# A decoder of twelve stages: bf16 mask rows, own PSUM banks for a stage's first group, the context turned inside the first attention

## The chip, the core and the metric

The kernel is one program on one core of a Trainium2 chip. It works with five engines that run side by side and meet only by semaphores: TensorE (PE in the profile; PEld is its loading of weights), VectorE (DVE), ScalarE (ACT), GpSimd (POOL) and SyncE (SP), which issues the transfers. The metric is the device time of one execution, in microseconds, lower is better.

## The reference

The input x is 64 sequences of 64 tokens with 128 features. Twelve blocks are added to it one after another, each on a norm of x. The change touches three softmax attentions and what stands between them:

```python
x = x + _L0_attn_ref(_layernorm(x), w_qkv, w_proj, b_proj)            # 16 heads of 8, causal
x = x + _L0_xattn_ref(_layernorm(x), ctx_1024, ctx_1024, Wq, ...)     # rotary tables, keys/values from ctx
x = x + _L0_ffn_ref(...)
x = x + _L1_attn_ref(...)                                             # decay (linear) attention
x = x + _L1_xattn_ref(_layernorm(x), ctx_1024, ctx_1024, mask, W_o)   # no projections of q, k, v
```

The last of them uses the normed x as queries and the context as keys and values, heads cut by columns, with a mask over keys:

```python
logits = jnp.einsum('bihu,bjhu->bhij', q, k) / jnp.sqrt(U)
bias = (1.0 - mask)[:, None, None, :] * 10000.0
weights = jax.nn.softmax(logits - bias, axis=-1)
attended = jnp.einsum('bhij,bjhu->bihu', weights, v).reshape(B, S, D)
return attended @ W_o
```

Seven more blocks follow, which the change leaves as they are but for one wait each on three engines in the first of them.

## The kernel before

All of x stays in SBUF, as 8 groups (NG) of 512 tokens; a group is 4 tiles (NT) of 128 tokens, or 8 sequences. Each stage is a block of its own, with an instruction list for every engine written out by hand; at a stage's end all engines meet at a barrier. Nothing is scheduled by a planner: the order in the code is the order on the engine.

`softmax_attention` builds three stages: self0 (kind SELF, causal), cross0 (ROPE, with rotary tables) and cross1 (PLAIN, without projections). Each works in 32 score steps i = 4 g + j, one for a tile of two sequences with all 16 heads. What step i needs:

- keys as a block matrix, made by GpSimd (`blocks`, L492), a product of 128x1024;
- `scores(i)` on TensorE: four matmuls of queries against that (L319), and in self0 and cross1 four more that add the mask to the same banks: the causal one from a bf16 table (L326), or in cross1 the rows of the mask (L329, `e.first` against `kmr(g)`, both f32). `kmr(g)` is the group's 512 mask values spread by a transfer over all 128 partitions (L239), and made into a bias by GpSimd (`masks`, L498);
- `front(i)` on VectorE: the maximum (L563) and its subtraction (L565), then `exps(i)` on ScalarE (L430), `turn_p(i)` on TensorE (L338), `copy_p(i)` on ScalarE (L436), `heads(i)` on TensorE (L352), `back(i)` on VectorE (L573, L575).

Beside the steps of group g the work for its neighbours is done, all of it through one PSUM bank, number 7, in an order that `misc_order` counts out: the transpose of the next group's norm (`turn`, L258, copied at L412), keys and queries (L251), values in two halves (L267, copied by VectorE at L555), the transpose of the previous group's output (`turn_out`, L154), its projection (L163) and the residual (L587). Each user of bank 7 waits until the one before has been copied out. The norm of a group is statistics on VectorE (L666, L672), the root on GpSimd (L680, L682) and the scaling on GpSimd (L706), two groups ahead.

Before a stage's first score step group 0 has to go through all of that, one thing after the other, and nothing covers it. On ScalarE the copy of the transposed group g+1 stands ahead of the exponential of the group's first step in self0 and cross1.

Between self0 and cross0 `turn_context` is a stage of its own: TensorE transposes the 8 groups of the context (L154) and ScalarE and VectorE copy them in turn (L4171, L4177). The context itself and the weights of the first stages are loaded by SyncE during self0. Ahead of cross1 a prefetch of later weights (L4196) is issued on the same SyncE queue that then carries the mask. `decay_attention`, the stage ahead of it, has 8 steps for each group; in the fifth the next group's norm is transposed (L756) and in the sixth copied (L761), but for the last group, which has no next.

## Time and profile before

| | |
|---|---|
| time, median of 3 runs | 3084.35 us (3076.04 to 3090.86) |
| the profiled execution, its span | 3088.41 us, 3086.5 us |
| TensorE busy, its weight loads | 2630.4 us (85%), 1848.2 us (60%) |
| VectorE, ScalarE, GpSimd busy | 1935.9 (63%), 1305.9 (42%), 1444.3 us (47%) |
| self0, from 7.8 to 196.8 us | 189.0 us, TensorE busy 166.22 |
| turning the context, to 205.7 | 8.9 us, TensorE busy 6.57 |
| cross0, up to about 415.4 | 209.7 us |
| decay attention, 676.0 to 1084.2 | 408.2 us, TensorE busy 402.61 |
| cross1, 1085.0 to 1278.4 | 193.4 us, TensorE busy 168.96 |

Busy times are an average over twelve stages with different limits. The three attentions have to be read inside: the stretches of steady work, where one engine is nearly always busy, and the few microseconds at a stage's start and end, where a chain runs from engine to engine. A row "[0.62 <-DVE arena L555]" says that the engine stood idle for 0.62 us before this instruction, until VectorE's instruction of line 555 was done. Matmuls are pipelined: how long one holds TensorE is read from its start to the start of the next line, not from its duration.

### The profile page before, as it was taken

The numbers are of one execution on the slowest core, as the hardware profiler recorded it, in microseconds if no ns is written. First come the engines' busy times: TensorE is split into PE (matmuls) and PEld (weight loads), VectorE is DVE, ScalarE is ACT, GpSimd is POOL, SyncE is SP. The second block draws the span as 40 slices with busy tenths as digits, with TensorE's granted clock in tenths as the row PEclk, the third lists the DMA queues.
The fourth block names the chain that finished last, engine by engine and source line by source line (L and its number), as shares of the span: only waits on it lengthen the run. The fifth ranks groups of instructions, "written<-read, shape, count | busy, mean of one in ns | idle before, by whom it ended". The sixth has DMA issues, their size and how long they took to land. (4 is left out here: it accounts for less than half of the span.)

```text
span 3086.5 us, 73053 instructions
## 1 busy us (share of the span) xinstructions
PE 2630.4 (85%) x28145; PEld 1848.2 (60%) x28145; DVE 1935.9 (63%) x4362; ACT 1305.9 (42%) x2205; POOL 1444.3 (47%) x1591
## 2 busy tenths in 40 slices
PE   7988849999999979886788888687787999899895
PEld 4655538987777746655233333254456888788784
DVE  4757771137676657543499999945665667776533
ACT  3533344431111134322566566343343666666553
POOL 5636732233122056154488888754473123322655
PEclk9989969999999989799799999997887999999998
DMA  9200005630000010035122222100000000000575
GB/s 331 93 1 2 1 8 166 173 101 3 3 3 2 3 57 15 1 94 170 49 66 69 70 72 65 52 1 1 5 2 8 6 8 20 12 9 26 164 217 153
DMA packets 116936, 177.68 MB, mean 58 GB/s; under 512 B 33264, under 2 KB 78576, under 8 KB 115952
## 3 DMA queue, kind: packets, MB, share of 16 engines
q1 hardware_dynamic: 101648, 156.46, 16.7%
q0 software_dynamic: 7168, 14.78, 1.4%
q8 instruction: 226, 3.70, 0.5%
q10 hardware_dynamic: 7776, 1.77, 0.3%
q14 instruction: 118, 0.97, 0.1%
HBM read 150.53 MB, written 38.40 MB: 61 GB/s over the span
## 5 line engine op out<-in xcount | busy, mean ns | idle before, releaser
L3214 POOL TENSOR_TENSOR arena<-arena 128x512 f32<-128x512 f32 x256 | 321.1, 1272 | 64.2 <-DVE arena L3306 55.4
L680 POOL TENSOR_SCALAR arena<-arena 128x4 f32<-128x4 f32 x95 | 21.9, 230 | 693.3 <-DVE arena L672 654.4
L3306 DVE TENSOR_TENSOR_SCAN arena<-ps,arena 128x512 f32<-128x512 f32 x256 | 312.9, 1222 | 31.0 <-ACT ps L3149 28.5
L2996 PE MATMUL ps<-arena,const_w 128*128 128x512 f32 x512 | 274.5, 621 | 16.3 <-DVE arena L3314 15.2
L163 PEld LDWEIGHTS ps<-L_attn_w,arena 128*128 128x128 f32 x1920 | 233.6, 194 | 51.9 <-issue 34.5
L163 PE MATMUL ps<-L_attn_w,arena 128*128 128x128 f32 x1920 | 251.9, 282 | 9.2 <-ACT arena L3079 4.7
L3149 ACT ACTIVATE ps<-arena,aneg 128x504 f32<-128x504 f32 x256 | 166.6, 677 | 62.4 <-DVE arena L3306 61.7
L2041 ACT ACTIVATE arena<-ps,L_attn_w 128x512 f32<-128x512 f32 x64 | 44.0, 687 | 331.6 <-PE ps L1975 331.6
L3314 DVE TENSOR_TENSOR arena<-arena,ps 128x512 f32<-128x512 f32 x256 | 170.8, 667 | 0.0
L436 ACT ACTIVATE arena<-ps 128x1024 f32<-128x1024 f32 x96 | 98.4, 1025 | 150.7 <-PE ps L338 150.7
L163 PE MATMUL ps<-L_attn_w,ct_all 128*128 128x128 f32 x1024 | 138.7, 287 | 24.8 <-DVE arena L2708 11.6
L1975 PE MATMUL ps<-arena,L_attn_w 128*128 128x512 f32 x336 | 159.2, 610 | 0.0
L2996 PEld LDWEIGHTS ps<-arena,const_w 128*128 128x128 f32 x512 | 93.6, 194 | 105.5 <-DVE arena L3314 69.2
L2221 POOL DMA_INDIRECT pair_in<-arena x64 | 64.1, 1001 | 183.9 <-DVE arena L2735 138.6
L163 PEld LDWEIGHTS ps<-L_attn_w,ct_all 128*128 128x128 f32 x1024 | 126.1, 197 | 34.8 <-DVE arena L2708 12.8
L430 ACT ACTIVATE arena<-arena 128x1024 f32<-128x1024 f32 x96 | 101.3, 1055 | 105.9 <-DVE arena L565 105.8
L492 POOL TENSOR_TENSOR arena<-arena,const_w 128x1024 f32<-128x1024 f32 x64 | 121.3, 1898 | 40.7 <-PE ps L326 34.5
L1195 DVE SCALAR_TENSOR_TENSOR arena<-ps,arena 128x64 f32 x108 | 30.7, 284 | 168.5 <-PE ps L981 159.3
L338 PE MATMUL ps<-const_w,arena 128*128 128x128 f32 x768 | 107.7, 285 | 21.2 <-ACT arena L430 21.1
L706 POOL TENSOR_SCALAR arena<-x_all,arena 128x128 f32<-128x128 f32 x156 | 122.2, 797 | 7.2 <-POOL arena L682 6.5
L352 PEld LDWEIGHTS ps<-arena 128*64 128x64 f32 x3072 | 99.5, 138 | 41.6 <-ACT arena L436 19.7
L565 DVE TENSOR_TENSOR arena<-ps,arena 128x1024 f32<-128x1024 f32 x96 | 117.6, 1225 | 3.3
(585 smaller groups left out, 6461.8 us busy)
## 6 DMA issues: line engine op xcount, KB each, us to landing
arena<-b_rows SPq DMA_DIRECT2D x128, 256.0 KB, 3.1
arena<-zone_w SPq DMA_DIRECT2D x54, 512.0 KB, 3.6
pair_in<-pair_free SPq DMA_DIRECT2D x1, 17680.0 KB, 77.3
ct_all<-pair_w SPq DMA_DIRECT2D x30, 578.0 KB
arena<-rt SPq DMA_DIRECT2D x24, 384.0 KB, 3.3
arena<-pair_w SPq DMA_DIRECT2D x10, 578.0 KB
arena<-pair_in SPq DMA_DIRECT2D x40, 130.0 KB
arena<-ctx SPq DMA_DIRECT2D x16, 256.0 KB, 4.1
```

What stands on the lines that cost most here:

```text
L163: ins = pe.matmul(out, src[:, j * P:(j + 1) * P], w, start=(i == 0), stop=(bias is None and i == len(chunks) - 1))
L338: ins = pe.transpose(e.bank(0, 2)[:, hp * P:(hp + 1) * P], sc(i)[:, hp * P:(hp + 1) * P], e.ident)
L430: a.activation(sc(i), sc(i), ACT.Exp, scale=scale).then_inc(s["p_ready"], 1)
L492: p_.tensor_tensor(kbd(i), repeat(k(g)[:, j * P:(j + 1) * P], HH), spread(e.hmask8, P), ALU.mult).then_inc(s["kbd_done"], 1)
L565: v.tensor_tensor(tiles(sc(i), H), s3, spread(mx, S), ALU.subtract).then_inc(s["s_sub"], 1)
L706: q.tensor_scalar(self.dst(g)[:, j * self.step:j * self.step + D], self.src(g)[:, j * D:(j + 1) * D], mv[:, 2 * j:2 * j + 1], rs[:, NT + j ...
L1975: pe.matmul(e.bank(i), W(w)[:, col], xnT(g), start=True, stop=True).then_inc(s["qkg_mm"], 1)
L2996: pe.matmul(acc(c), e.ident, hc(m, c), start=(k == 0), stop=(k == N - 1)).then_inc(s["acc_mm"], 1)
L3149: a.activation(tiles(at(i), NB)[:, :, 1:S], tiles(delta(g, c), NB)[:, :, 1:S], ACT.Exp, scale=e.aneg[:, c * N + k:c * N + k + 1]).then_inc ...
L3214: q.tensor_tensor(bu(m, c), du(g, c), bs(m), ALU.mult).then_inc(s["bu_done"], 1)
L3306: v.tensor_tensor_scan(hs(m, c), at(2 * m + c), bu(m, c), 0.0, ALU.mult, ALU.add).then_inc(s["hs_done"], 1)
L3314: v.tensor_tensor(hc(m, c), hs(m, c), cbank(m), ALU.mult).then_inc(s["hc_done"], 1)
```

## The change

It does four things.

1. *Mask rows in bf16.* The mask is loaded once at the start (64 sequences in 64 partitions). In self0 GpSimd makes the bias of it and cuts it into three bf16 parts whose sum is the f32 value (`mask_parts`). In cross1 VectorE zeroes `km_all`, and SyncE writes the three parts of a group into three rows of each half of it, 6 transfers for a group instead of one. The mask's four matmuls take the bf16 selector `e.three` (ones in three rows) against these rows. `masks` on GpSimd is gone.
2. *Own banks for group 0.* In a stage's first group keys, queries and the second half of the values go to banks that nothing else uses yet, and wait for no copy of one another. In self0 and cross1 the first score step stands ahead of the value products on TensorE, and on VectorE the first maximum and subtraction stand ahead of the copies of the values and of the statistics of group 1. In cross0 the order on VectorE stays.
3. *The context is turned in self0*: one group of transposes in the fourth step of every group on TensorE, its copy on ScalarE. The stage `turn_context` is gone.
4. *Group 0's norm is made a stage earlier*: for cross0 in self0 (statistics at step 12, root at 16, scaling at 20, transpose at 27), for cross1 in the last group of the decay attention. Both find it in `e.firstT` and start without it.

The diff, cut to its core:

```diff
-            k = g - 1 if step in ("ot", "y") else g + 1
-            if 0 <= k < NG:
+            k = g - 1 if step in ("ot", "y") else g if step in ("ctx", "next") else g + 1
+            if 0 <= k < NG and (step != "next" or g == NEXT):
...
+NEXT = 6
+SELF = {"banks": {"k": 0, "q": 1, "v1": 6}, "before": ["turn", "k", "q"], "slots": ["turn", "k", "q", "v0", "v1", "ot", "y", "ctx", "next"]}
+ROPE = {"banks": {"k": 0, "kr": 1, "q": 2, "qr": 3, "v1": 6}, "before": ["k", "kr", "q", "qr"], "slots": ["k", "kr", "turn", "q", "qr", "v0", "v1", "ot", "y"]}
+PLAIN = {"banks": {"v1": 6}, "before": [], "slots": ["turn", "v0", "v1", "ot", "y"]}
...
+    ready = 0 if kind is SELF else 1
+    at = lambda step, g: e.bank(kind["banks"].get(step, 7) if g == 0 else 7)
...
+            q_b, k = q, e.CT
+            q = xnT = lambda g: e.firstT if g < ready else q_b(g)
+            km_all = room.take(GT).bitcast(BF16)
+            kmr = lambda g: km_all[:, (g % 2) * GT:(g % 2 + 1) * GT]
...
+                sp.wait_ge(s["m_zero"], 1)
                 for g in range(NG):
                     if g >= 2:
                         sp.wait_ge(s["s_mm"], NT * (g - 1))
-                    sp.dma_start(kmr(g), mask[g * NB:(g + 1) * NB, :].rearrange("b k -> (b k)").partition_broadcast(P)
-                                 ).then_inc(s[("m_in0", "m_in1")[g % 2]], 16)
+                    for h in range(2):
+                        for i in range(3):
+                            sp.dma_start(kmr(g)[h * S + i:h * S + i + 1, :],
+                                         e.mask_parts[g * NB:(g + 1) * NB, i * S:(i + 1) * S]
+                                         ).then_inc(s[("m_in0", "m_in1")[g % 2]], 16)
...
-                if use[step, g] >= 1:
+                if rope and step == "v1" and g == 0:
+                    pe.wait_ge(s["b_cp"], 1)
+                elif use[step, g] >= 1 and not (g == 0 and (ready or step in kind["banks"]) and step in kind["before"] + ["v0", "v1"]):
                     pe.wait_ge(s["misc_cp"], use[step, g])
-                return e.bank(7)
+                return at(step, g)
 
...
+            def context(g):
+                bank7("ctx", g)
+                if g == 0:
+                    pe.wait_ge(e.late["ctx"], 16 * NG)
+                transpose_group(pe, e, e.bank(7), e.ctx_in[:, g * GT:(g + 1) * GT]).then_inc(s["misc_mm"], 1)
+
+            def turn_next():
+                bank7("next", NEXT)
+                pe.wait_ge(s["nx_xn"], NT)
+                transpose_group(pe, e, e.bank(7), e.firstN).then_inc(s["misc_mm"], 1)
...
+                if j == 0 and kind is PLAIN:
+                    pe.wait_ge(s[("m_in0", "m_in1")[g % 2]], 96 * (g // 2 + 1))
...
-                            ins = pe.matmul(tile(b2, h), e.first[rows, :], repeat(kmr(g)[rows, t:t + S], HH),
+                            ins = pe.matmul(tile(b2, h), e.three[rows, :], repeat(kmr(g)[rows, t:t + S], HH),
...
+            if not rope:
+                scores(0)
             values("v0", 0)
             values("v1", 0)
             if rope:
-                pe.wait_ge(s["b_cp"], 1)
-            scores(0)
+                scores(0)
...
+                if j == 3 and kind is SELF:
+                    context(g)
...
+                if i == NT * NEXT + 3 and kind is SELF:
+                    turn_next()
...
-            def masks(g):
-                if kind is PLAIN and g < NG:
-                    p_.wait_ge(s[("m_in0", "m_in1")[g % 2]], 16 * (g // 2 + 1))
-                    p_.tensor_scalar(kmr(g), kmr(g), -1.0, 10000.0 * float(HD) ** 0.5, ALU.add,
-                                     ALU.mult).then_inc(s["m_done"], 1)
-
-            normed(0)
+            def mask_parts():
+                own = Chain(p_, s["m_own"])
+                part = lambda i: e.mask_parts[:, i * S:(i + 1) * S]
+                p_.wait_ge(e.late["mask"], 16)
+                own.step(p_.tensor_scalar(e.mask_rest, e.mask_rest, -1.0, 10000.0 * float(HD) ** 0.5, ALU.add, ALU.mult))
+                for i in range(2):
+                    own.step(p_.tensor_copy(part(i), e.mask_rest))
+                    own.step(p_.tensor_tensor(e.mask_rest, e.mask_rest, part(i), ALU.subtract))
+                own.step(p_.tensor_copy(part(2), e.mask_rest))
+
+            if not ready:
+                normed(0)
             if rope:
                 rotated(0, k(0), 0)
+            blocks(0)
+            if rope:
                 rotated(0, q(0), 1)
...
+                if kind is SELF and i == NT * (NEXT - 3):
+                    mask_parts()
+                if kind is SELF and i == NT * (NEXT - 2):
+                    nxt.rstd(p_, s, 0, 0, 1e-5)
+                if kind is SELF and i == NT * (NEXT - 1):
+                    p_.wait_ge(s["ah_rstd"], 1)
+                    nxt.scale(p_, s["nx_xn"], 0, e.firstN, nxt.rs(0))
...
+            if kind is PLAIN:
+                v.memset(km_all, 0.0).then_inc(s["m_zero"], 1)
+            if rope:
+                take_values("v0", 0)
+                take_values("v1", 0)
+            if rope:
+                stats(1)
...
+                if i == 0 and not rope:
+                    take_values("v0", 0)
+                    take_values("v1", 0)
+                    stats(1)
...
-                if c == 4 and g + 1 < NG:
+                if c == 4:
                     pe.wait_ge(s["v_done"], k + 2)
-                    ln.turn(pe, g + 1)
+                    if g + 1 < NG:
+                        ln.turn(pe, g + 1)
+                    else:
+                        pe.wait_ge(s["nx_xn"], NT)
+                        transpose_group(pe, e, e.bank(3), e.firstN).then_inc(s["nx_tr"], 1)
...
+            ahead.rstd(q, s, 0, 0, 1e-5)
+            q.wait_ge(s["ah_rstd"], 1)
+            ahead.scale(q, s["nx_xn"], 0, e.firstN, ahead.rs(0))
...
+    sp.dma_start(e.mask_rest, e.mask_rows).then_inc(e.late["mask"], 16)
...
-def turn_context(nc, e):
-
-    with block_of(nc, "turn_context", "c_mm c_cp") as (block, s):
-        @block.sync
-        def _(sp):
-            sp.wait_ge(e.late["others"], 16 * (len(e.blobs) - 2))
-
-        @block.tensor
-        def _(pe):
-            pe.wait_ge(e.late["ctx"], 16 * NG)
-            for g in range(NG):
-                transpose_group(pe, e, e.bank(g), e.ctx_in[:, g * GT:(g + 1) * GT]).then_inc(s["c_mm"], 1)
-
-        @block.scalar
-        def _(a):
-            for g in range(0, NG, 2):
-                a.wait_ge(s["c_mm"], g + 1)
-                a.activation(e.CT(g), e.bank(g), ACT.Copy).then_inc(s["c_cp"], 1)
-
-        @block.vector
-        def _(v):
-            for g in range(1, NG, 2):
-                v.wait_ge(s["c_mm"], g + 1)
-                v.tensor_copy(e.CT(g), e.bank(g)).then_inc(s["c_cp"], 1)
+            v.tensor_copy(e.three, e.first)
 
 
 def clear(nc, e, *parts):
```

Three places are shown below as they stand in the queues. A name in brackets is the semaphore waited for, under the name of the block that first had it (all read self0_2_...); ps is PSUM, arena the shared SBUF space.

TensorE from the end of self0 to the first scores of cross0. Before:

```order
L52 UNCONDITIONAL_BRANCH
L4161 UNCONDITIONAL_BRANCH [waits barrier_Pool_Activation_PE_DVE_SP_release]
L154 MATMUL ps<-const_w,arena 128x128 [waits late_ctx]
L154 MATMUL ps<-const_w,arena 128x128 x31
L52 UNCONDITIONAL_BRANCH
L242 UNCONDITIONAL_BRANCH [waits barrier_Pool_Activation_PE_DVE_SP_release]
L357 MATMUL ps<-L_xattn_w 128x128
L358 MATMUL ps<-L_xattn_w,const_w 128x128
L251 MATMUL ps<-ct_all,L_xattn_w 128x512
L251 MATMUL ps<-ct_all,L_xattn_w 128x512 [waits self0_2_misc_cp]
L258 MATMUL ps<-const_w,arena 128x128 [waits self0_2_ln_xn,self0_2_misc_cp]
L258 MATMUL ps<-const_w,arena 128x128 [waits self0_2_ln_xn] x3
```

and with the change:

```order
L52 UNCONDITIONAL_BRANCH
L254 UNCONDITIONAL_BRANCH [waits barrier_Pool_Activation_PE_DVE_SP_release]
L385 MATMUL ps<-L_xattn_w 128x128
L386 MATMUL ps<-L_xattn_w,const_w 128x128
L265 MATMUL ps<-ct_all,L_xattn_w 128x512 x2
L265 MATMUL ps<-first_t,L_xattn_w 128x512 x2
L282 MATMUL ps<-L_xattn_w,ct_all 64x128 x8
L282 MATMUL ps<-L_xattn_w,ct_all 64x128 [waits self0_2_b_cp]
L282 MATMUL ps<-L_xattn_w,ct_all 64x128 x7
L345 MATMUL ps<-arena 64x512 [waits self0_2_rope_done,self0_2_kbd_done]
```

The 32 transposes and one of the two barriers are gone, as are the transposes of group 0's norm, and the projections and values follow each other with one wait, on the copy of the bias row.

TensorE from the start of cross1 to the first transpose of probabilities. Before:

```order
L258 MATMUL ps<-const_w,arena 128x128 [waits self0_2_ln_xn] x4
L267 MATMUL ps<-const_w,ct_all 64x128 [waits self0_2_misc_cp]
L267 MATMUL ps<-const_w,ct_all 64x128 x7
L267 MATMUL ps<-const_w,ct_all 64x128 [waits self0_2_misc_cp]
L267 MATMUL ps<-const_w,ct_all 64x128 x7
L319 MATMUL ps<-arena 64x512 [waits self0_2_m_done,self0_2_misc_cp,self0_2_kbd_done]
L319 MATMUL ps<-arena 64x512 x3
L329 MATMUL ps<-arena,const_w 64x512 x4
L319 MATMUL ps<-arena 64x512 [waits self0_2_kbd_done]
L319 MATMUL ps<-arena 64x512 x3
L329 MATMUL ps<-arena,const_w 64x512 x4
L258 MATMUL ps<-const_w,arena 128x128 [waits self0_2_ln_xn,self0_2_misc_cp]
```

and with the change:

```order
L345 MATMUL ps<-arena,first_t 64x512 [waits self0_2_kbd_done]
L345 MATMUL ps<-arena,first_t 64x512 x3
L357 MATMUL ps<-arena,three 64x512 [waits self0_2_m_in0]
L357 MATMUL ps<-arena,three 64x512 x3
L282 MATMUL ps<-const_w,ct_all 64x128 x16
L345 MATMUL ps<-arena,first_t 64x512 [waits self0_2_kbd_done]
L345 MATMUL ps<-arena,first_t 64x512 x3
L357 MATMUL ps<-arena,three 64x512 x4
L272 MATMUL ps<-const_w,arena 128x128 [waits self0_2_ln_xn,self0_2_misc_cp]
L272 MATMUL ps<-const_w,arena 128x128 [waits self0_2_ln_xn] x3
L366 MATMUL ps<-const_w,arena 128x128 [waits self0_2_p_ready]
```

The first score step moved ahead of the values and now holds a wait on the mask's transfer (m_in0) in its middle; the transposes of group 0's norm are gone.

VectorE at the start of self0. Before:

```order
L555 TENSOR_TENSOR arena<-ps,const_w 128x32x16 [waits self0_2_misc_mm] x2
L666 BN_STATS arena<-x_all 128x6 [waits late_x1]
L666 BN_STATS arena<-x_all 128x6 x3
L672 BN_AGGR arena<-arena 128x2 [waits setup_1_loaded]
L672 BN_AGGR arena<-arena 128x2 x3
L563 TENSOR_REDUCE arena<-ps 128x16 [waits self0_2_s_mm]
L565 TENSOR_TENSOR arena<-ps,arena 128x1024 [waits self0_2_s_max]
```

and with the change:

```order
L611 TENSOR_REDUCE arena<-ps 128x16 [waits self0_2_s_mm]
L613 TENSOR_TENSOR arena<-ps,arena 128x1024 [waits self0_2_s_max]
L603 TENSOR_TENSOR arena<-ps,const_w 128x32x16 [waits self0_2_misc_mm] x2
L726 BN_STATS arena<-x_all 128x6 [waits late_x1]
L726 BN_STATS arena<-x_all 128x6 x3
L732 BN_AGGR arena<-arena 128x2 [waits setup_1_loaded]
L732 BN_AGGR arena<-arena 128x2 x3
```

The first reduce and subtract moved ahead of the two copies of values (x2), and so ahead of the statistics of group 1.

## Rows read from the trace of the kernel before

**Rows 1.** Busy by stretch, cross1's steady part: stretch, length, busy of each engine (x instructions), clock, DMA.

```profile
1110.00:1265.00 155.00, 146.60 (x1998) 94.15 (x1996) 109.97 (x232) 68.69 (x72) 90.47 (x83) 0.98 0.04 12
```

**Rows 2.** Timeline of TensorE, cross1: start us, us, engine, line, [idle before <-releaser].

```profile
1187.05 1.04 PE L329 MATMUL ps<-arena,const_w 64*64 64x512 f32 x8
1188.02 1.16 PE L163 MATMUL ps<-L_xattn_w,arena 128*128 128x128 f32 x8
...
1195.40 1.09 PE L338 MATMUL ps<-const_w,arena 128*128 128x128 f32 x8 [0.65 <-ACT arena L430]
...
1205.77 0.66 PE L154 MATMUL ps<-const_w,arena 128*128 128x128 f32 x4 [0.62 <-DVE arena L555]
1206.26 1.09 PE L338 MATMUL ps<-const_w,arena 128*128 128x128 f32 x8
```

**Rows 3.** Timeline of TensorE, self0.

```profile
104.81 0.40 PE L326 MATMUL ps<-half 64*64 64x512 bf16 x4
...
105.13 1.09 PE L267 MATMUL ps<-L_attn_w,arena 128*64 128x128 f32 x16
```

**Rows 4.** Timeline of VectorE, cross1.

```profile
1200.38 0.69 DVE L555 TENSOR_TENSOR arena<-ps,const_w 128x512 f32<-128x512 f32 x1 [2.60 <-PE ps L267]
...
1205.03 0.68 DVE L555 TENSOR_TENSOR arena<-ps,const_w 128x512 f32<-128x512 f32 x1
```

**Rows 5.** Timeline of VectorE, residual additions, cross1.

```profile
1231.50 0.69 DVE L587 TENSOR_TENSOR x_all<-ps,x_all 128x512 f32<-128x512 f32 x1 [1.76 <-PE ps L163]
...
1251.89 0.69 DVE L587 TENSOR_TENSOR x_all<-ps,x_all 128x512 f32<-128x512 f32 x1 [1.44 <-PE ps L163]
...
1268.06 0.68 DVE L587 TENSOR_TENSOR x_all<-ps,x_all 128x512 f32<-128x512 f32 x1
```

**Rows 6.** Timeline of VectorE, residual additions, self0.

```profile
172.54 0.69 DVE L587 TENSOR_TENSOR x_all<-ps,x_all 128x512 f32<-128x512 f32 x1 [1.02 <-PE ps L163]
...
187.32 0.68 DVE L587 TENSOR_TENSOR x_all<-ps,x_all 128x512 f32<-128x512 f32 x1
```

**Rows 7.** DMA issue (size, us to landing), then the timeline of cross1's start.

```profile
L_attn_w<-L_xattn SPq DMA_DIRECT2D x1, 3204.0 KB, 10.3
...
1096.00 0.62 POOL L498 TENSOR_SCALAR arena<-arena 128x512 f32<-128x512 f32 x1 [3.86 <-DMA arena<-mask]
...
1098.84 0.87 DVE L666 BATCH_NORM_STATS2 arena<-x_all 128x6 f32<-128x128 f32 x4
...
1109.15 1.97 PE L338 MATMUL ps<-const_w,arena 128*128 128x128 f32 x8 [3.06 <-ACT arena L430]
```

**Rows 8.** Timeline of VectorE, from self0's end to cross0's start.

```profile
196.07 0.69 DVE L587 TENSOR_TENSOR x_all<-ps,x_all 128x512 f32<-128x512 f32 x1 [3.58 <-PE ps L163]
...
205.72 0.88 DVE L666 BATCH_NORM_STATS2 arena<-x_all 128x6 f32<-128x128 f32 x4 [0.72 <-PEq L55]
```

**Rows 9.** Timeline of cross0's start, then busy by stretch as in rows 1.

```profile
226.31 1.23 DVE L563 TENSOR_REDUCE arena<-ps 128x16 f32<-128x1024 f32 x1
...
231.67 0.66 PE L258 MATMUL ps<-const_w,arena 128*128 128x128 f32 x4
...
210.00:226.00 16.00, 11.89 (x50) 5.42 (x52) 4.54 (x11) 0.60 (x1) 8.48 (x9) 0.50 0.00 1
228.00:232.00 4.00, 3.15 (x15) 1.59 (x15) 2.68 (x4) 1.32 (x2) 4.00 (x5) 1.00 0.00 0
```

**Rows 10.** Timeline of self0's start.

```profile
18.05 2.04 PE L251 MATMUL ps<-arena,L_attn_w 128*128 128x512 f32 x2 [0.78 <-ACT arena L412]
...
23.55 1.97 PE L267 MATMUL ps<-L_attn_w,arena 128*64 128x128 f32 x16 [0.79 <-DVE arena L555]
...
26.18 0.86 DVE L666 BATCH_NORM_STATS2 arena<-x_all 128x6 f32<-128x128 f32 x4
...
27.91 1.23 DVE L563 TENSOR_REDUCE arena<-ps 128x16 f32<-128x1024 f32 x1 [0.45 <-PE ps L326]
```

**Rows 11.** Timeline of TensorE, decay attention.

```profile
961.17 0.66 PE L756 MATMUL ps<-const_w,arena 128*128 128x128 f32 x4 [0.16 <-DVE arena L2082]
```

115 lines of the change are left out of this document (66 added, 49 removed).

## The prediction

> **What bounds the kernel now.** The stages run one after another, so what a stage saves comes off the end unless it is lost inside the stage. I therefore read, in this order, the stretches by stage, then the order of one engine inside a stage, then who waits for whom there. In the last attention of the three that the change edits (I call it cross1; self0 is the first and cross0 the one with rotary tables) TensorE is busy for 146.6 us of 155 at a granted clock of 0.98, VectorE for 110 [rows 1]: TensorE's queue is the bound, and its few waits show what comes next. Each group of four score steps has two of them, 0.65 us for ScalarE's exponential ahead of a transpose, and 0.62 us for VectorE's copy of the values ahead of the transpose of the output [rows 2]. At the stage starts the picture is another: one chain passes through all engines, TensorE at half clock (granted 0.50 between 210 and 226 us, 1.00 from 228 on) [rows 9].
>
> **The mask product in bf16 (cross1).** A score step adds the mask by four matmuls of 512 columns. In f32 they hold TensorE from 1187.05 to 1188.02, 0.97 us until the next line starts [rows 2]; the causal mask of self0 has the same form in bf16 and takes 104.81 to 105.13, 0.32 us [rows 3]. That is 0.65 us less on each of 32 steps, 20.8 us of TensorE's time. Three of a group's four lie on its path: 1.95 us. The fourth does not. From the second half of the values to the output's transpose VectorE has its own chain (copy of values at 1200.38, statistics, a reciprocal, a whole reduce and subtract, next copy of values at 1205.03 for 0.68 us) [rows 4], 5.4 us that the mask does not touch, and TensorE already waits 0.62 us for its end [rows 2]. With a shorter score step it gets there sooner and waits 0.62 + 0.65 = 1.27 us. The 0.65 us wait for the exponential stays as it is: the copy of the transposed norm stands ahead of the exponential on ScalarE, and both start from a matmul that the same score step precedes. So 1.95 us a group, for groups 1 to 5: 9.7 us. Group 6 has no statistics, VectorE's chain is 1.2 us shorter, most of the four count: 20.39 us between two residual additions [rows 5] become 18.1, 2.3 us less. The last group has neither values nor statistics and is bound by a loop through all engines, 16.17 us [rows 5]; self0's last group, whose mask is bf16 already, takes 14.78 [rows 6]. Cross1 keeps a second statistics step there, so I take 1.2 of the 1.4 us. Group 0 has one step at half clock (1.3 us) and two more with one loss of 0.65, 1.9 us. The sum is 15.1 us. GpSimd's step on the mask goes too, but GpSimd isn't waited for.
>
> A page of the Trainium skill would make this much less. "TensorE: Matmul & The Clock Gate", section Part 3 on packing small matmuls, says that matmuls on different tiles of the array run at once, so four would last hardly longer than one; then only the difference of one would be saved. The 0.97 against 0.32 us speak against it.
>
> **The start of cross1.** The norm and transpose of group 0 leave it. One would expect a gain. But the scores of group 0 now stand ahead of both value products, and in the middle of them TensorE waits for the mask. The mask's transfer is issued right behind the prefetch of 3204 KB, which takes 10.3 us to land [rows 7]; before, GpSimd got the mask at 1096.00, with the values being made meanwhile. The new transfers are tiny, but they are issued after the same prefetch on the same queue, and I let them land at the same time. Then: mask products end at 1096.7, two value products at half clock 1.97 us each [rows 10] to 1100.6, copy 0.7, statistics of group 1 at 1101.2 instead of 1098.84 [rows 7]. Everything later hangs on it, since ScalarE copies the transposed group 1 before its first exponential. GpSimd's fill of ones (0.5 us, with handoffs 0.8) is out of that way now, so the first transpose of probabilities starts 1.6 us later than 1109.15 [rows 7]: +1.6 us, an expected loss. Bounds: -4.2 if the small transfers land early, +3 if each of the 6 needs its own time.
>
> **Turning the context.** The separate stage between self0 and cross0 reaches from 196.76 (end of the last residual) to 205.72 [rows 8]. One boundary between stages remains, which took 0.7 us: -8.2 us. The 8 groups of transposes go into self0, behind the heads of the fourth step. TensorE moves on 0.49 us after such a group starts (1205.77 to 1206.26) [rows 2], ScalarE's copy lies in its idle time, and bank 7 has just been freed by the residual. TensorE bounds self0 as well: 8 x 0.49 = +3.9 us. Lower bound 0, if all of it fell into waits; upper bound 8 x 0.66 = 5.3.
>
> **Norms made ahead.** For cross0 they are made in self0: statistics and scaling fall on VectorE and GpSimd beside TensorE, the transpose costs 0.5 us. For cross1 the decay stage pays one transpose, 0.66 us and the 0.16 us wait ahead of it [rows 11], +0.8 us. The six small operations that split the mask run on GpSimd in self0, where it idles; if that cover were gone they would cost some 2 us once (an estimate). The cast of the selector in setup is 0.2 us.
>
> **The start of cross0.** Before, first scores reach VectorE at 226.31, 20.6 us after the stage's 205.72 [rows 8, 9]. Now four projections, each in a bank of its own, and both value products follow one another without a wait. TensorE begins at half clock, and with about 5 us of unbroken work I expect it to rise, as it rose after the unbroken stretch before 228 [rows 9]. The chain is then: keys 3.0 us, rotated keys 5.1, VectorE 5.9, GpSimd's sum 7.2 and block matrix 9.1, rotated queries 10.4, statistics of group 1 done at 11.7, scores read from 11.7 on. That is 8.9 us sooner; transposing group 1 (231.67 before) [rows 9] comes 8.7 us sooner. With half clock throughout it is 5.0. I take 8.0.
>
> **The start of self0.** Keys and queries no longer wait for each other's copy. But statistics of group 1 are now behind the first scores on VectorE. Before they began at 26.18, at the end of the second value product's copy [rows 10]. Now: both projections end at 19.3 (18.05 plus 2.04 less the 0.78 us wait [rows 10]), query copy to 20.0, scores at half clock 2.4 us as now (from the end of the values at 25.5 to 27.91 [rows 10]), two value products to 26.3, a copy, statistics at 27.0. Group 1's transpose and the keys behind it come 0.8 us later: +0.8. Bounds: -1 to +1.5.
>
> **Sum.** +0.2 +0.8 +3.9 +0.5 (self0) -8.2 -8.0 (cross0) +0.8 (decay) +1.6 -15.1 (cross1) = -23.5 us. The profiled execution took 3088.4 us with a span of 3086.5; it lies 4.1 us above the median of the runs shown, 3084.35. So 3064.9 for it, 3060.9 for the median: I predict 3061. Less than 0.5% (15.4 us) can't be told from no change here.
>
> **Rivals.**
> - *The shorter score step frees less.* If VectorE's chain or the loop through ScalarE takes back half of the steady gain (5 of 9.7 us), the clock at cross0's start stays at half (3 us), and the context costs its upper bound (1.4 us), the sum is -14: 3070. For it: VectorE is busy 71% of the time [rows 1] and is waited for already [rows 2]. Against it: self0's last group runs at 14.78 us with the bf16 form [rows 6].
> - *The mask lands early.* On one queue a small transfer may be done before a large one issued ahead of it. Then cross1's first chain starts 5.8 us sooner than I forecast: 3055. Against it: the present mask, issued behind the prefetch, was 10 us under way. The Trainium skill, "DMA: Bandwidth & Descriptors", section Queues, rings and completion order, says that completion isn't first in, first out per issuing engine, though every DMA engine takes its descriptors in order; by the second half of this the trace agrees.
> - *The clock gives way (slower than before).* TensorE would wait longer at a time in cross1 (1.27 us a group where it waits 0.62). If this let the clock fall to its lower level in a third of cross1's steady work (146.6 less 18.9 = 127.7 us [rows 1]), that third takes twice its 42.6 us: 3104. It decides from 23.5 us of such work on. For it: the clock was at 0.50 from 210 to 226 with TensorE busy 11.9 us of 16 [rows 9]. Against it: those waits were denser, and the clock held 0.98 through waits of 0.65 us [rows 1, 2]. The Trainium skill, "TensorE: Matmul & The Clock Gate", section A second HAM failure mode, warns that frequent short idling between groups of matmuls makes the clock swing; no stretch of this trace's steady parts shows it.
>
> **How the numbers follow.** Forecast 0.60 (3054 to 3068), less gain 0.24, early mask 0.12, clock 0.04. The range takes in the two nearer rivals and the spread of runs: 3047 to 3076. Faster by over 0.5% means under 3069: all of the forecast and early mask, and a tenth of the lesser gain, 0.74; same 0.22; slower 0.04.
>
> **What would show it.** In the changed profile: mask products start to next line in 0.3 us; 19.2 us between residual additions in cross1 with a wait of 1.2 to 1.3 us ahead of the output's transpose; some 21.0 us in self0; TensorE waiting for the mask's transfer until 10 us after the prefetch was issued; cross0's first reduce 11 to 15 us after its stage begins. The forecast is wrong if the wait for VectorE grows past 1.3 us, if cross1's first transpose of probabilities is not later relative to its stage, or if self0's groups grow by more than 0.6 us.

## The result and the profile after

| | before | changed |
|---|---|---|
| time, median | 3086.7 us, 4 runs | 3064.6 us, 4 runs (3062.2 to 3067.9) |
| ratio, 95% interval | | 0.9934 [0.9906, 0.9963] |
| the same, measured again beside other kernels | 3089.5 us, 7 runs | 3066.6 us, 0.9924 [0.9902, 0.9945] |
| profiled execution, span | 3088.41 us, 3086.5 us | 3062.19 us, 3060.1 us |

The change is faster by 22 us; forecast were 23.5, 3061 us of 3047 to 3076. Line numbers move: the bf16 mask product, L329 before, is L357 now, the transpose of probabilities L366, scores L345, residual L635, statistics L726. The columns of all rows below are those of the rows ahead of the prediction.

Cross1's steady part first, TensorE in one group of the changed kernel, to be read against [rows 2]:

```profile
1159.49 1.09 PE L366 MATMUL ps<-const_w,arena 128*128 128x128 f32 x8 [0.65 <-ACT arena L462]
...
1165.64 0.40 PE L357 MATMUL ps<-arena,three 64*64 64x512 bf16 x4
1165.96 1.09 PE L282 MATMUL ps<-const_w,ct_all 128*64 128x128 f32 x16
...
1169.21 0.66 PE L154 MATMUL ps<-const_w,arena 128*128 128x128 f32 x4 [1.26 <-DVE arena L603]
```

The mask products hold TensorE for 0.32 us instead of 0.97. The wait for ScalarE is still 0.65 us, the one for VectorE's copy of values has doubled from 0.62 to 1.26. The same part by stretch and the residual additions on VectorE [rows 1, 5]:

```profile
1110.00:1240.00 130.00, 116.29 (x1742) 82.40 (x1742) 105.13 (x221) 63.78 (x68) 83.77 (x74) 1.00 0.01 2
```

```profile
1211.58 0.69 DVE L635 TENSOR_TENSOR x_all<-ps,x_all 128x512 f32<-128x512 f32 x1 [1.12 <-PE ps L163]
1229.62 0.69 DVE L635 TENSOR_TENSOR x_all<-ps,x_all 128x512 f32<-128x512 f32 x1 [1.02 <-PE ps L163]
1245.15 0.68 DVE L635 TENSOR_TENSOR x_all<-ps,x_all 128x512 f32<-128x512 f32 x1
1255.14 0.69 DVE L635 TENSOR_TENSOR x_all<-ps,x_all 128x512 f32<-128x512 f32 x1 [4.03 <-PE ps L163]
```

TensorE is busy 89% of the time where it was 95%: part of the saved work became waiting. The four intervals up to 1211.58 are 19.21 us each (21.15 before); 18.04 (20.39) and 15.53 (16.17) follow.

The start of cross1, all engines [rows 7]. The last residual addition of the stage before begins at 1073.36:

```profile
1073.36 0.69 DVE L2184 TENSOR_TENSOR x_all<-ps,x_all 128x512 f32<-128x512 f32 x1 [7.50 <-PE ps L163]
...
1076.37 8.65 SPq L250 DMA_DIRECT2D arena<-mask_parts  x12
...
1086.28 0.64 PE L357 MATMUL ps<-arena,three 64*64 64x512 bf16 x4 [6.64 <-DMA arena<-mask_parts]
...
1091.19 0.86 DVE L726 BATCH_NORM_STATS2 arena<-x_all 128x6 f32<-128x128 f32 x4
...
1098.41 1.28 ACT L462 ACT_TABLE_LOAD   x1
...
1100.81 1.97 PE L366 MATMUL ps<-const_w,arena 128*128 128x128 f32 x8 [3.06 <-ACT arena L462]
```

TensorE waits 6.64 us for a mask of 1 KB a transfer; everything behind it is late. And cross0's start, TensorE, with VectorE's first reduce, then the clock (the third number from the end of a stretch's row is the granted one) [rows 8, 9]:

```profile
201.47 0.77 PE L385 MATMUL ps<-L_xattn_w 128*128 128x128 f32 x2 [1.69 <-PEq L55]
...
212.14 1.09 PE L345 MATMUL ps<-arena 64*64 64x512 f32 x8 [1.52 <-POOL arena L519]
213.91 1.91 PE L345 MATMUL ps<-arena 64*64 64x512 f32 x8 [0.67 <-POOL arena L530]
...
220.52 0.66 PE L272 MATMUL ps<-const_w,arena 128*128 128x128 f32 x4
```

```profile
213.29 1.22 DVE L611 TENSOR_REDUCE arena<-ps 128x16 f32<-128x1024 f32 x1 [0.59 <-PE ps L345]
```

```profile
205.00:208.00 3.00, 3.00 (x5) 1.15 (x5) 1.50 (x2) 0.00 (x0) 0.47 (x1) 0.63 0.00 0
208.00:211.00 3.00, 2.62 (x34) 1.73 (x32) 2.09 (x4) 0.00 (x0) 2.92 (x3) 1.00 0.01 3
...
213.00:216.00 3.00, 2.33 (x13) 0.49 (x10) 2.45 (x2) 0.19 (x1) 2.74 (x6) 0.67 0.00 0
```

The last addition of self0 begins at 199.81, so the context's stage has gone. The projections run without a pause, the clock goes from 0.50 to 1.00 during them, and in this execution it gives way again behind the waits of 1.52 and 0.67 us.

### The profile page after: what moved, and what is told of

It reads as the page before. It is cut to its first block and busy times, and to the rows that moved or that the text cites. A ratio compares the mean times of both kernels' runs of the same rounds, so it can differ in the third digit from the quotient of the medians.

```text
span 3060.1 us, 72797 instructions
## 1 busy us (share of the span) xinstructions
PE 2595.7 (85%) x28017; PEld 1835.5 (60%) x28017; DVE 1931.9 (63%) x4360; ACT 1306.9 (43%) x2209; POOL 1440.3 (47%) x1589
## 3 DMA queue, kind: packets, MB, share of 16 engines
q0 software_dynamic: 7168, 14.78, 1.4%
## 5 line engine op out<-in xcount | busy, mean ns | idle before, releaser
L611 DVE TENSOR_REDUCE arena<-ps 128x16 f32<-128x1024 f32 x96 | 116.4, 1212 | 23.3 <-PE ps L354 12.1
L366 PE MATMUL ps<-const_w,arena 128*128 128x128 f32 x768 | 106.4, 283 | 23.0 <-ACT arena L462 22.7
```

The source lines that it names most:

```text
L366: ins = pe.transpose(e.bank(0, 2)[:, hp * P:(hp + 1) * P], sc(i)[:, hp * P:(hp + 1) * P], e.ident)
L611: v.tensor_reduce(mx, s3, AX.X, ALU.max).then_inc(s["s_max"], 1)
```

## The experiments

The kernels named in the expectations are the changed one with an edit. Medians, and the ratio to the kernel before on the same chip. The ratio is taken from all runs, so it need not be that of two medians:

| run | edit | median, us | ratio, 95% interval |
|---|---|---|---|
| f32_mask | mask product in f32 | 3079.4 | 0.9971 [0.9958, 0.9983] |
| values_first | order at cross1's start | 3057.6 | 0.9906 [0.9889, 0.9922] |
| mask_first | prefetch behind the mask | 3061.2 | 0.9917 [0.9900, 0.9933] |
| ctx_stage | context in its own stage | 3067.0 | 0.9930 [0.9914, 0.9947] |
| after_again | none | 3066.6 | 0.9924 [0.9902, 0.9945] |
| stats_first | statistics ahead of a copy | 3048.2 | 0.9866 [0.9849, 0.9882] |
| exp_first | first exponential ahead of a copy | 3064.3 | 0.9906 [0.9881, 0.9932] |
| one_bank | one bank for keys, queries | 3074.5, one run | |
| hold_clock | products without use | 3059.6, one run | |
| f32_stats | f32_mask and stats_first | 3065.4, one run | |
| all_four | four of them together | 3030.2 | 0.9804 [0.9785, 0.9823] |

### The mask product, and who takes back the fourth (f32_mask, stats_first, f32_stats)

```diff
-                            sp.dma_start(kmr(g)[h * S + i:h * S + i + 1, :],
-                                         e.mask_parts[g * NB:(g + 1) * NB, i * S:(i + 1) * S]
+                        sp.dma_start(kmr(g)[h * S:h * S + 1, :],
+                                     e.mask_rest[g * NB:(g + 1) * NB, :]
...
-                            ins = pe.matmul(tile(b2, h), e.three[rows, :], repeat(kmr(g)[rows, t:t + S], HH),
+                            ins = pe.matmul(tile(b2, h), e.first[rows, :], repeat(kmr(g)[rows, t:t + S], HH),
```

> The changed kernel with one part undone: in the last attention the mask goes to TensorE in f32 (one f32 row and the f32 selector instead of three bf16 rows and the bf16 selector; 2 transfers a group instead of 6, and GpSimd in self0 does only the first of its six mask steps). My theory (a group's four f32 mask products cost 4 x 0.65 us, of which the wait for VectorE gives back one): intervals between residual additions of cross1 go from 19.21 back to 21.15 us, the wait ahead of the output's transpose from 1.26 to 0.62, the last group from 9.99 to about 9.6 plus its mask, the group before from 15.53 to about 16.2; the stage some 14 us longer, all else alike: 3078 us. Rival, the gain came from the fewer GpSimd steps or the way the mask arrives and not from the product: intervals stay near 19.2 and the time near 3065.

Residual additions of f32_mask on VectorE in cross1, and TensorE ahead of the output's transpose:

```profile
1201.28 0.69 DVE L630 TENSOR_TENSOR x_all<-ps,x_all 128x512 f32<-128x512 f32 x1 [1.77 <-PE ps L163]
1222.41 0.69 DVE L630 TENSOR_TENSOR x_all<-ps,x_all 128x512 f32<-128x512 f32 x1 [1.76 <-PE ps L163]
1242.81 0.69 DVE L630 TENSOR_TENSOR x_all<-ps,x_all 128x512 f32<-128x512 f32 x1 [1.44 <-PE ps L163]
1258.98 0.68 DVE L630 TENSOR_TENSOR x_all<-ps,x_all 128x512 f32<-128x512 f32 x1
```

```profile
1154.41 0.66 PE L154 MATMUL ps<-const_w,arena 128*128 128x128 f32 x4 [0.62 <-DVE arena L598]
```

21.13, 20.40 and 16.17 us, the intervals of the kernel before, and its wait of 0.62. So the type of the product makes 1.93, 2.36 and 0.64 us a group, and neither the transfers nor GpSimd's fewer steps do, since neither goes back to what it was; the kernel takes some 13 us more. The rival falls. The final interval does not go back with the type: it was 9.60 us before, 9.99 with the change, 9.93 here. From the last addition of the decay stage to the first transpose of probabilities it took 27.59 us against 27.45 (1100.41 less 1072.82; 1100.81 less 1073.36), with 2 transfers a group instead of 6. That is no proof that their number costs nothing: the first mask product starts 12.31 us behind the last addition (1085.13) where it was 12.92, so 0.6 us sooner, and at the lower clock it is itself longer in f32.

```diff
                     if not rope:
-                        take_values("v0", g + 1)
                         if g + 2 < NG:
                             stats(g + 2)
+                        take_values("v0", g + 1)
```

> The changed kernel with one swap on VectorE, in the two attentions without rotary tables: the statistics of group g+2 stand ahead of the copy of the first half of the values instead of behind it, where VectorE was idle 1.81 us (cross1) and 3.21 us (self0). My theory (VectorE's chain from that copy to the copy of the second half holds the transpose of the output, and took back one of the four mask savings): the wait ahead of the output's transpose goes from 1.26 us to nearly nothing, intervals in cross1 from 19.21 to about 18.0 and in self0 from 20.89 to about 19.7, for six groups of each: 14 us less than the changed kernel, 3051 us. Rival, the loop of scores, exponential and transposes, or GpSimd's norm that starts from these statistics, sets the group's length: less than 3 us.

TensorE of stats_first at the place of the 1.26 us, then its residual additions:

```profile
1135.47 0.66 PE L154 MATMUL ps<-const_w,arena 128*128 128x128 f32 x4
```

```profile
1139.43 0.69 DVE L635 TENSOR_TENSOR x_all<-ps,x_all 128x512 f32<-128x512 f32 x1 [1.03 <-PE ps L163]
1157.47 0.69 DVE L635 TENSOR_TENSOR x_all<-ps,x_all 128x512 f32<-128x512 f32 x1 [1.02 <-PE ps L163]
```

The wait is gone, the interval is 18.04 us, and self0's went from 20.89 to 19.73 (126.97 to 146.70). The kernel takes 18 us less than the changed one, where 14 were expected. In the traces, too, cross1's last addition comes 18.0 us sooner (1237.14 instead of 1255.14). Four intervals of each stage make 9.3 of them, and the way to the first residual, in which the swaps of groups 0 and 1 lie, 3.6 in self0 (67.79 instead of 71.36) and 2.0 in cross1 (59.38 us behind the last addition of the stage before instead of 61.36). That is 14.9. The other 3 us lie between cross0 and cross1 and in two intervals of self0, 21.61 and 8.75 us in the changed kernel's trace, where the swap changes nothing or one execution differs from the next. That VectorE's chain made the wait is shown.

> The changed kernel with the f32 mask of the run f32_mask and the order of statistics of the run stats_first together, to see how many of a group's four mask products count once VectorE's chain is out of the way. My theory (it was this chain that took back the fourth): cross1's intervals come to about 20.5 us, 2.4 to 2.6 above the 18.04 of the run stats_first, where the two f32 and bf16 kernels with the old order differ by 1.93. Rival, something else than VectorE's chain takes the fourth, so that the difference stays 1.93: 19.97 us.

f32_stats, residual additions in cross1:

```profile
1149.11 0.69 DVE L630 TENSOR_TENSOR x_all<-ps,x_all 128x512 f32<-128x512 f32 x1 [1.45 <-PE ps L163]
1169.50 0.69 DVE L630 TENSOR_TENSOR x_all<-ps,x_all 128x512 f32<-128x512 f32 x1 [1.44 <-PE ps L163]
```

20.39 us, 2.35 above the bf16 kernel with the same order. A little under the 2.4 expected, but not the 1.93 of the rival: with the chain moved, 0.42 of the fourth product's 0.65 us counts. What takes the other 0.23 is not shown. The swap is worth 0.75 us a group with the f32 mask (21.14 to 20.39) and 1.17 with the bf16 one.

### The start of cross1 (values_first, mask_first, exp_first)

```diff
-            if not rope:
+            if kind is SELF:
                 scores(0)
             values("v0", 0)
             values("v1", 0)
-            if rope:
+            if kind is not SELF:
                 scores(0)
...
-            if rope:
+            if kind is not SELF:
                 take_values("v0", 0)
                 take_values("v1", 0)
                 stats(1)
```

> The changed kernel with another order at the start of cross1 alone: both value products of group 0 stand ahead of its scores on TensorE, and on VectorE both copies of values and the statistics of group 1 ahead of the first reduce, as they did before the change. My theory (the statistics of group 1 stood behind the wait for the mask's transfer, and that chain sets the first transpose of probabilities): the transfer lands at the same place, but the norm of group 1 is ready by then; the first transpose of probabilities comes 27.45 less 7 = about 20 us after the last residual addition of the stage before, and the kernel takes about 7 us less, 3058 us. Rival, the chain from the mask's landing through reduce, table load and exponential binds alone: 2 us less, 3063 us.

values_first, VectorE and TensorE:

```profile
1077.64 0.86 DVE L725 BATCH_NORM_STATS2 arena<-x_all 128x6 f32<-128x128 f32 x4
...
1085.75 0.64 PE L357 MATMUL ps<-arena,three 64*64 64x512 bf16 x4 [7.69 <-DMA arena<-mask_parts]
...
1092.62 1.97 PE L366 MATMUL ps<-const_w,arena 128*128 128x128 f32 x8 [3.06 <-ACT arena L462]
```

The mask lands where it did (13.08 us behind the last addition at 1072.67; 12.92 before this edit), the statistics of group 1 no longer wait for it, and the first transpose of probabilities comes at 19.95 instead of 27.45 us. That is 7.5 us there, and 6 to 9 in the kernel's time, by the ratio of the unedited one in its two sets of runs.

```diff
-            prefetch(nc, e, "L3_xattn")
...
+                    if g == 1:
+                        sb, dram = e.late_blobs["L3_xattn"]
+                        sp.dma_start(sb, dram).then_inc(e.late["L3_xattn"], 16)
```

> The changed kernel with the prefetch of L3_xattn's weights moved from ahead of cross1 to behind the mask transfers of its first two groups, on the same queue. My theory (the mask's small transfers wait behind the prefetch of 3204 KB): TensorE gets the mask of group 0 about 3.5 us sooner (6.6 us of waiting become about 3), the first transpose of probabilities comes 3.5 us sooner, and the small boundary of the prefetch's own stage goes too: 3061 us. Rival, the twelve issues of 0.72 us each set the landing and not the prefetch: less than 1 us, 3065 us.

mask_first, the same place:

```profile
1074.04 0.69 DVE L2187 TENSOR_TENSOR x_all<-ps,x_all 128x512 f32<-128x512 f32 x1 [9.04 <-PE ps L163]
...
1081.83 0.64 PE L360 MATMUL ps<-arena,three 64*64 64x512 bf16 x4 [2.56 <-DMA arena<-mask_parts]
...
1096.09 1.97 PE L369 MATMUL ps<-const_w,arena 128*128 128x128 f32 x8 [3.06 <-ACT arena L465]
```

The wait for the mask falls from 6.64 to 2.56 us, the mask product comes 7.79 us behind the last addition instead of 12.92, and the first transpose of probabilities at 22.05. So the transfers did stand behind the prefetch of 3204 KB; my 3.5 us were too few, 5.4 came. Some 0.7 of them are due to an earlier issue, as the prefetch's own small stage is gone too: the first mask transfer is issued 2.3 us behind the last addition (1076.31) instead of 3.0 (1076.37). What is left is the issuing: six of them take 4.3 us of SyncE's queue (8.64 us for twelve). The Trainium skill, "DMA: Bandwidth & Descriptors", section Queues, rings and completion order, has each DMA engine take its descriptors in ring order; by that the trace agrees.

```diff
+                if i == 0 and kind is PLAIN:
+                    exps(i)
                 if j == 0 and not rope:
                     turned(g + 1)
...
+                if i or kind is not PLAIN:
+                    exps(i)
```

> The changed kernel with one swap on ScalarE, once, at the start of cross1: the first exponential stands ahead of the copy of group 1's transposed norm. My theory (the exponential's input is ready since 1089.5 us, but it and its table load of 1.28 us start only behind that copy, at 1098.4): the first transpose of probabilities comes right behind the transposes of group 1's norm, 3.0 us sooner; 3062 us. Rival, the copy that now comes later holds a later step (bank 7 for the values of group 1) and takes it back: nothing gained.

exp_first, ScalarE and TensorE:

```profile
1077.62 1.28 ACT L462 ACT_TABLE_LOAD   x1 [16.01 <-PEq L4253]
...
1088.14 0.64 PE L357 MATMUL ps<-arena,three 64*64 64x512 bf16 x4 [6.56 <-DMA arena<-mask_parts]
...
1099.43 1.91 PE L366 MATMUL ps<-const_w,arena 128*128 128x128 f32 x8
```

From the mask product to the first transpose of probabilities 11.29 us instead of 14.53, and no wait ahead of it. Now the table load lies in ScalarE's idle time at the stage's start. The residual of group 0 comes 58.43 us behind the last addition instead of 61.36, so 2.9 of the 3.2 us are kept; the median, 2 us lower, does not resolve that. The Trainium skill, "ScalarE: Activation LUTs", section What ACT_TABLE_LOAD costs, adds a drain of 1.38 us to the load at every switch to another set; here the exponential began 0.01 us behind the load's end (1098.41, 1.28, 1099.70), and the trace decides.

### The context (ctx_stage) and the clock (one_bank, hold_clock)

The first run puts `turn_context` back between self0 and cross0 and takes `context` out of self0:

```diff
-                if j == 3 and kind is SELF:
-                    context(g)
...
+        turn_context(nc, e)
```

> The changed kernel with the context turned in a stage of its own between self0 and cross0 again, and no transposes of it in self0. My theory: self0's intervals between residual additions go down by 0.43 us each, 3.5 us in all, and from its last residual addition to cross0's first matmul 0.97 us become 8.93: 4.4 us slower than the changed kernel, 3069 us. Rival, the transposes of the context in self0 cost more than their own time (bank 7 and ScalarE's copy push others): intervals fall by 0.8 us or more and the time stays at 3065.

TensorE in ctx_stage, the first matmul of cross0:

```profile
209.61 0.46 PE L384 MATMUL ps<-L_xattn_w 128*128 128x128 f32 x2 [1.45 <-PEq L55]
```

The undisturbed intervals in self0 are 20.46 and 19.29 us instead of 20.89 and 19.72: 0.43 a group. From the last addition (200.39) to cross0's first matmul it takes 9.22 us instead of 1.66. That is 3.4 us against 7.6, so about 4 in the traces; the medians (3067.0 and 3066.6) do not show it, and could not, with 3 us either way. So this part of the change is a gain in the traces only; in the kernel's time it is not shown.

```diff
-SELF = {"banks": {"k": 0, "q": 1, "v1": 6}
+SELF = {"banks": {"v1": 6}
```

> The changed kernel without the banks of their own for keys and queries of group 0 in self0 (both go to bank 7, and the queries wait for the copy of the keys); the order stays. My theory of why self0's start came 1.1 us sooner where I had it 0.8 us later: the two projections run without a pause (3.78 us for both) and TensorE's clock is at its higher level behind them, so scores and values of group 0 take half of what they took. Here the queries wait some 0.8 us; expected that the first scores take 1.9 us or more instead of 1.09 and the statistics of group 1 start 2 us later than 24.92. Rival, the clock rises in any case at that time and only the 0.8 us is lost: the first scores take 1.09 us.

TensorE at self0's start, the changed kernel, then one_bank:

```profile
15.23 3.78 PE L265 MATMUL ps<-arena,L_attn_w 128*128 128x512 f32 x4 [0.69 <-ACT arena L444]
19.98 1.09 PE L345 MATMUL ps<-arena 64*64 64x512 f32 x8 [0.96 <-POOL arena L530]
...
21.21 1.97 PE L282 MATMUL ps<-L_attn_w,arena 128*64 128x128 f32 x32
```

```profile
19.30 2.04 PE L265 MATMUL ps<-arena,L_attn_w 128*128 128x512 f32 x2 [0.78 <-ACT arena L444]
22.12 1.98 PE L345 MATMUL ps<-arena 64*64 64x512 f32 x8 [0.78 <-ACT arena L444]
```

With the pause of 0.78 us between the projections the scores take 1.98 us, without it 1.09. This execution's first norm came 1.15 us later; less that, statistics of group 1 (28.24 against 24.92) are 2.2 us late and the first residual (74.95 against 71.36) 2.4.

That the pause alone decided the clock is not shown, though, for the other traces hold this same start ten times more, with the projections unbroken. In six of them the scores took 1.09 us; in f32_mask, mask_first, hold_clock and all_four they took 1.98 or 1.99. TensorE in mask_first:

```profile
15.30 3.78 PE L268 MATMUL ps<-arena,L_attn_w 128*128 128x512 f32 x4 [0.69 <-ACT arena L447]
20.04 1.98 PE L348 MATMUL ps<-arena 64*64 64x512 f32 x8 [0.96 <-POOL arena L533]
```

In the first three of these four the statistics of group 1 begin at 26.03 to 26.09 and the first residual at 72.22 to 72.41. Against them one_bank, less its 1.15 us, is 1.0 us late at the statistics and 1.4 to 1.6 at the residual. That much the pause costs; whether scores of group 0 get the higher clock differs from one execution to the next without it.

```diff
             if rope:
+                pe.matmul(e.bank(4), e.ident, e.CT(0), start=True, stop=True)
+                pe.matmul(e.bank(4)[:, 0:256], e.ident, e.CT(0)[:, 0:256], start=True, stop=True)
                 scores(0)
+                pe.matmul(e.bank(4)[:, 0:256], e.ident, e.CT(0)[:, 0:256], start=True, stop=True)
```

> The changed kernel with three products without use at the start of cross0 (512 and 256 columns ahead of the scores of step 0, 256 behind them), where TensorE waited 1.52 and 0.67 us for GpSimd, to see what held the transposing of group 1 at 19.05 us behind the stage's first matmul where I had 18.0 or less. Theory A (the clock, which fell with those waits): the scores of step 1 take 1.09 instead of 1.91 us and the keys of group 1 1.12 instead of 1.96, and the norm of group 1 is transposed 1.6 us sooner, at 17.4. Theory B (GpSimd, whose norm of group 1 ends at 17.5 and whose next block matrix at 19.3): the clock holds, but TensorE waits for GpSimd instead, the transposing comes at 17.5 or later, and the scores of step 2, 19.63 us after the stage's first matmul now, at 19.3: 0.3 us gained in all. Theory C: the clock falls all the same, nothing changes.

TensorE in hold_clock, cross0's first matmul at 201.77:

```profile
214.29 1.09 PE L345 MATMUL ps<-arena 64*64 64x512 f32 x8
...
219.25 0.66 PE L272 MATMUL ps<-const_w,arena 128*128 128x128 f32 x4
...
221.17 1.09 PE L345 MATMUL ps<-arena 64*64 64x512 f32 x8 [1.27 <-POOL arena L533]
```

The clock held, the norm of group 1 was transposed 17.48 us behind the stage's first matmul instead of 19.05, and then TensorE waited 1.27 us for GpSimd's block matrix: the next scores at 19.40 instead of 19.63. The numbers are those of theory B. But the products need not have been the reason. In after_again, the changed kernel without them, the stage began at 200.97, and TensorE reads:

```profile
213.40 1.09 PE L345 MATMUL ps<-arena 64*64 64x512 f32 x8 [0.67 <-POOL arena L530]
...
218.37 0.66 PE L272 MATMUL ps<-const_w,arena 128*128 128x128 f32 x4
220.39 1.09 PE L345 MATMUL ps<-arena 64*64 64x512 f32 x8 [1.37 <-POOL arena L530]
```

That is 17.40 and 19.42 us, behind waits for GpSimd of 1.18 and 0.67 us and with the clock at 1.00. It held in mask_first, f32_mask, one_bank, f32_stats, all_four and stats_first too, in the last through a wait of 1.86 us; it fell in the changed kernel's first trace, in exp_first and in values_first. What the fall costs can be read from either pair, a quarter of a microsecond at the scores of step 2, since GpSimd is next; what makes it fall stays open.

### Together (all_four)

Edits values_first, mask_first, exp_first and stats_first in one kernel.

> The changed kernel with four of the edits together: values ahead of scores at cross1's start, the prefetch behind the first mask transfers, the first exponential ahead of the copy of the transposed norm, and the statistics of group g+2 ahead of the copy of values. My theory: at cross1's start the first three take turns at the same chain and don't add up to their sum of 16; the mask comes 7.8 us after the last residual addition of the stage before, the reduce and subtract 2.5 us behind it, the exponential 1.1 us, so the first transpose of probabilities at 12 us instead of 27.45 us: 15 us less there, and 18 us less from the statistics as measured: 3034 us. Rival, GpSimd (two block matrices, the fill of ones, the norm of group 1, 11.2 us behind that residual addition) or the half clock takes back half of the 15: 3041 us.

The same start in all_four:

```profile
1068.32 0.69 DVE L2189 TENSOR_TENSOR x_all<-ps,x_all 128x512 f32<-128x512 f32 x1 [9.13 <-PE ps L163]
...
1080.18 1.09 PE L369 MATMUL ps<-const_w,arena 128*128 128x128 f32 x8 [0.57 <-ACT arena L465]
```

The first transpose of probabilities comes 11.86 us behind the last addition (12 expected), and already at the full clock (1.09 us where it took 1.97). The kernel takes 3030.2 us, 1.9% less than before the change and some 36 less than the changed one; 3034 were expected. The rival, that GpSimd or the clock takes back half, falls.

### What the same kernel does twice (after_again)

> The changed kernel itself once more, as the yardstick for the runs beside it and to see which of its stretches repeat. Both theories: 3064 to 3068 us; intervals between residual additions of 19.21 us in cross1 and 20.89 us in self0. My reading that the 21.61 us of self0's second group and the last 3.9 us of difference between the two profiled executions, in stages that the change does not touch, belong to single executions says that they fall otherwise here; if they belong to the change they come back.

The intervals of 19.21 and 20.89 us came back. The 21.61 us of self0's second group did not (20.90 here): it belonged to that execution. The profiled span was 3061.7 us, 24.8 below the one before the change where it was 26.4 first. Up to cross1's end the gain is 22.5 us in the first execution and 22.1 in this one; what lies beyond, 3.9 and 2.7 us, is in stages that the change leaves alone, and the medians, 22 and 23 us apart, do not have it.

## Why the prediction was right, and where not

By its own terms, from the profiled executions (before and changed), in us:

| term | forecast | measured |
|---|---|---|
| cast, self0's start, context of its first group | +1.5 | +0.1 |
| self0 from its first to its last residual | +3.9 | +3.6 (2.9 in the second execution) |
| the stage of the context gone | -8.2 | -8.0 |
| start of cross0 up to its first residual | -8.0 | -8.8 |
| decay, the transpose for cross1 | +0.8 | +0.8 |
| start of cross1 | +1.6 | +1.8 |
| cross1: group 0 and first full group | -3.85 | -3.9 |
| the four full groups behind | -7.8 | -7.7 |
| last groups | -3.5 | -2.6 |
| forecast by no term: start of decay +1.3, from cross0's first residual to there +0.8 | 0 | +2.1 |
| sum, to the end of cross1 | -23.5 | -22.5 |

- **The mask product: right**, mechanism and size. The wait for VectorE grew from 0.62 to 1.26 us as forecast (1.27), the one for the exponential stayed, and f32_stats shows that VectorE's chain took most of the fourth saving, 0.42 of 0.65 us. One argument for it was wrong: 0.97 against 0.32 us do not speak against packed matmuls that run at once. The trace has a single one of the bf16 matmuls at 0.376 us and all four in 0.40 (L326), a single f32 record at 0.589 and eight of them, two for each matmul, in 1.04, the second four beginning at 1187.48 (L329). So the four do run beside each other in both types, and the 0.65 us is what the type changes for all four together.
- **The step on the last group was mis-sized**: 1.2 us forecast, 0.64 measured, in f32_mask too. Self0's last group with its bf16 mask, from which I took the 1.2, was the wrong neighbour; that the loop through all engines holds more of cross1's is my guess, and no run tests it. The final interval went from 9.60 to 9.99 us, but it lies between 8.75 (mask_first) and 10.00 us in runs that leave it alone, and the clock falls at different times inside it: granted 0.83 from 1245 to 1250 us in the changed kernel, 1.00 over the first five microseconds in mask_first (1239 to 1244).
- **The start of cross1: right**, +1.8 where the edit list reads like a gain; the mask's small transfers came no sooner than the large one ahead of them. The early mask, a rival, needed the prefetch moved.
- **The start of self0 failed**: +0.8 us forecast for the keys of group 1, and in the profiled execution they came at 32.28 us instead of 33.40. "Scores at half clock 2.4 us as now" was the step: I gave cross0's unbroken projections the higher clock but left self0's two at the lower. They run 3.78 us without a pause, the scores behind them took 1.09 and both value products 1.97 us in all. Where the scores did take 1.98 us, as forecast (f32_mask, mask_first, hold_clock), the clock rose during the value products, statistics of group 1 began at 26.03 to 26.09 instead of the 27.0 forecast, and the keys came at 33.41 to 33.46: neither gain nor loss. So the 0.8 was too much at either clock, and the 1.1 us gained belong to the execution.
- **The start of cross0**: first reduce at 11.8 us (11.7 forecast), in after_again too. I carried those 8.7 us over to the transposing of group 1. In the profiled execution it came only 6.9 us sooner (25.95 to 19.05), as the clock gave way once more; in after_again, where it held, 8.5 us sooner (17.40). At the first residual the gain was 8.8 us, and 7.9 to 10.7 us in the traces of the other runs whose cross0 starts the same way (66.90 before, 56.16 to 59.05 us behind the stage's first matmul), with falls of the clock in places of their own. The forecast 8.0 lies at the lower end of that scatter, and since there is one trace of the kernel before, no more can be told.
- **The context**: 0.43 us a group, not 0.49. The last term, 0.5 for the next stage's norm, stands in the last group but one: 15.69 us against 14.78, 0.9 with the context.
- **Not foreseen**: the decay stage starts at the lower clock and leaves it at its own time. A stretch from some 2.5 to 7.5 us behind its first matmul, before and changed:

```profile
680.00:685.00 5.00, 5.00 (x79) 3.05 (x78) 2.79 (x7) 0.69 (x1) 3.28 (x3) 0.85 0.00 0
```

```profile
668.00:673.00 5.00, 5.00 (x77) 3.18 (x75) 2.12 (x4) 0.69 (x1) 3.06 (x3) 0.66 0.00 0
```

Granted 0.85 there and 0.66 here with TensorE busy throughout; its first residual came 1.3 us later (61.04 and 62.34 us behind the first matmul) though the work is the same. It is not the change that moved it: in f32_mask, ctx_stage, exp_first, one_bank, stats_first and all_four, with the changed kernel's decay stage, the first residual comes 61.01 to 61.05 us behind, in mask_first 59.34. The decay's +0.8 varies as well: its last interval, 42.85 before and 43.68 after, is 45.2 to 45.3 us in seven of the other runs. Part of the misses offset each other in the sum, and that it came within 1 us of the forecast is in part luck.
- **The rivals**: the steady clock did not give way, 1.00 in cross1 with waits of 1.26 us; nor did the shorter step free less. But that no stretch of the steady parts shows the clock swing leaves out a single fall in cross0: in the trace before, the granted clock is 0.51 from 343.5 to 347.0 us, where a wait of 1.11 us for ScalarE ends at 343.74, and the group takes 24.82 us instead of 23.30; after the change it falls there once too (0.72 from 352 to 358).

## What to carry to other kernels

When a step of the bounding engine gets shorter, look for the engine whose chain it meets next: here moving a norm's statistics into VectorE's idle time, ahead of a copy, gave 18 us, where the whole change had given 22. Before something small is issued, see what large transfer stands ahead of it on its queue, and before an engine's first instruction of a stage waits for late data, put ahead of it what does not need them. At a stage's start price the same instructions at both clocks, and look at the same start in several executions before a cause is named: here two single traces each seemed to show what decides the clock, and the other traces took it back.

## What the hardware did that I had not expected

- The clock at a stage's start differs between executions of the same instructions: the first eight matmuls behind self0's unbroken projections took 1.09 us in seven traces and 1.98 or 1.99 in four. Pauses of 1.26 and 0.65 us in cross1's full work left it at 1.00.
- At cross0's start it stayed at 1.00 through waits for GpSimd of 0.6 to 1.9 and 0.67 us in seven traces without any added work, and fell in three.
- Four matmuls on tiles of 64x64 run beside each other in f32 as in bf16: 0.40 us for four bf16 ones of 0.376 each.
- Issuing a transfer of one mask row took SyncE's queue 0.72 us each (8.65 us for twelve).
- In one execution (ctx_stage) TensorE stood 1.26 us with no releaser in the profile, at 97.45, and ran at the lower clock behind it; that group took 23.67 us instead of 20.46. What stopped it the trace does not show, and it stays open.
